# A graph layer's first aggregation by a written slot plan, with one count matrix fewer and row arithmetic on GpSimd

## The chip, the cores and the metric

One core of a Trainium2 chip. The time is device microseconds of one launch; of three runs of the kernel before, the median is 2729.93 us (2727.49 to 2730.72). Engine names as in the profile: PE is TensorE, DVE VectorE, ACT ScalarE, POOL GpSimd, SP SyncE; PEld is PE's load of weights.

## The reference

Two residual blocks over 6250 nodes with 256 features, each on the normed input. The first is two graph convolutions, the second a graph attention that routes to four experts. The change lies in the first block's first layer (and moves one tile group in its second):

```python
def _gcn_layer(src, dst, h, W, b):            # 100000 edges, sorted by dst
    ones = jnp.ones(src.shape[0], dtype=h.dtype)
    deg_out = jnp.clip(segment_sum(ones, src, num_segments=6250), 1.0)
    deg_in = jnp.clip(segment_sum(ones, dst, num_segments=6250), 1.0)
    h = h * (deg_out ** (-0.5))[:, None]
    agg = segment_sum(h[src], dst, num_segments=6250)
    return (agg * (deg_in ** (-0.5))[:, None]) @ W + b

h = relu(_gcn_layer(src, dst, layernorm(x), W1, b1))
x = x + _gcn_layer(src, dst, h, W2, b2)
x = x + ffn(layernorm(x)[None], ...)[0]       # attention over 131072 edges, 4 experts
```

## The kernel before, in words

The nodes stand in 49 tiles of 128 (`NT`), the edges in 784 tiles of 128 (`EC`), in the order of their destination. The destinations crowd at the low nodes, so a tile there covers few of them and later tiles cover more. The kernel runs in blocks one after the other: `prologue`, `aggregate1`, `transform`, `aggregate2`, `finish_nodes`, and then the attention.

`prologue` norms x into `x_sb`, counts the out-degrees by one-hots (DVE makes them, L483, PE multiplies them, L627), writes the scaled x to a table in HBM (`table1`, SP, L426) and works out, on DVE, per tile where its window of destinations begins (L512 to L533: one row of 348 numbers) and each edge's place in it (L542 on). A matmul spreads the row over the partitions (`ps_win`). POOL clears two buffers in it, `agg` (L446) and the count buffers in `big` (L449).

`aggregate1` sums the messages in two ways.

- *Groups.* The tiles from `TD` on are taken four at a time (`GT`). POOL gathers each tile's 128 source rows from the table (L848, one indirect DMA a tile, into one of `SETS` = 4 message buffers), ACT makes the one-hots of the destinations (L815, L822), PE multiplies (`message_sums`, L709), and DVE adds the result into `agg` at the window (L895). One group is one turn of the loop over k on every engine, called a slot below.
- *Count matrices.* For the first `TD` tiles no message is gathered. They are divided into nine ranges (`BOUNDS`, counted from 0 here). Three tiles a slot get one-hots of source and destination from DVE (L864, L865); PE turns them into small blocks of counts, a *unit* of one to three tiles (L932, four PSUM banks `ps_unit`), and DVE adds each unit into a count buffer (L878). There are two buffers, `a_buf`, used in turn: range a uses buffer a mod 2. When a range is built, SP stores the buffer to HBM for layer two (`a_tab`, L797, 3136 KB), PE multiplies it with `x_sb` in 98 matmuls into `ps_apply` (L950, 25 in each of four slots, `RATE`), DVE adds that to `agg`, and ACT clears the buffer for the range after next (L835), five turns of ACT's own loop after the slot of the last matmuls. The first addition of a range waits for that clearing (`cleared`).

Beside that, the in-degrees are counted in 98 chunks of eight tiles (L885 on DVE, L958 on PE), one and two in turn in slots 1 to 48, the rest after slot 106.

Nothing schedules this but the order in which the code is written: in a turn k PE does the units of k, the sums of k, the slot's matmuls of a count matrix and its degree chunks. DVE does the one-hots for the units of k + 1, the addition of sums k - 1, the additions of the units of k, and degree one-hots. ACT makes the first half of the one-hots of group k + 1, once the sums of k - 3 are done, then the second half of group k.

`transform` multiplies by W1. `aggregate2` gathers and sums the same groups again (L1147) and reads the nine count matrices back (L1099) for 9 x 98 matmuls (L1241).

Of the kernel before, what the change touches and what calls it, by code (L numbers as in the profile page):

```python
# [35 lines left out]
ND = 10  # L36
NDC = NT * ND
BOUNDS = (0, 105, 150, 183, 210, 234, 258, 279, 297, 316)
NA = len(BOUNDS) - 1
TRIPLES, PAIRS = BOUNDS[1], BOUNDS[2]  # L40
TD = BOUNDS[-1]
GG = (EC - TD) // GT
assert TD + GG * GT == EC


def dense_units():

    units, slots = [], []
    for t in range(0, TD, 3):
        sizes = (3,) if t < TRIPLES else (2, 1) if t < PAIRS else (1,) * min(3, TD - t)  # L50
        slots.append(range(len(units), len(units) + len(sizes)))
        for n in sizes:
            units.append((t, n))
            t += n
    return units, slots


UNITS, UNIT_SLOTS = dense_units()
NU = len(UNITS)
FIRST_UNIT = [next(u for u, (t, _) in enumerate(UNITS) if t == b) for b in BOUNDS[:-1]]  # L60
LAST_UNIT = [u - 1 for u in FIRST_UNIT[1:]] + [NU - 1]
RANGE_OF = [sum(t >= b for b in BOUNDS[1:]) for t, _ in UNITS]
BUILT_IN = [next(k for k, us in enumerate(UNIT_SLOTS) if u in us) for u in LAST_UNIT]
ROW_OFF = GG + NU
# [35 lines left out]
def program(nc, x, src, src_rest, dst, dst_rest, w1, b1, w2, b2, w_gat, att_src, att_dst, b_gat,  # L100
# [9 lines left out]
    with ExitStack() as top:  # L110
# [38 lines left out]
        with ExitStack() as nodes:  # L149
            x_sb = sb("x_sb", [P, NT, D], F32, nodes)  # L150
            with ExitStack() as gnn:
                def gb(name, shape, dt=F32):
# [11 lines left out]
                    nrel=gb("nrel", [P, GG * GT]),  # L164
                    dst_hi=gb("dst_hi", [P, EC], BF16),
                    dst_lo=gb("dst_lo", [P, EC], BF16),
                    iota_nd=gb("iota_nd", [P, NDC], F16),
# [205 lines left out]
def prologue(g, src, src_rest, dst, dst_rest):  # L373
# [3 lines left out]
    with ExitStack() as c:  # L377
        def sb(name, shape, dt=F32):
# [6 lines left out]
        rel = sb("rel", [P, EC])  # L385
        tmp = sb("tmp_f", [P, EC])
# [20 lines left out]
                 "sum", "mean", "var", "sd", "deg", "sdeg", "ab", "ta", "tv", "tst", "far", "farall")  # L407
# [23 lines left out]
        def _(pool):  # L431
# [10 lines left out]
            nc.gpsimd.iota(g["big"][:, 0:NDC], pattern=[[1, NDC]], base=0, channel_multiplier=0,  # L442
                           allow_small_or_imprecise_dtypes=True).then_inc(S["iota2"], 1)
            pool.wait_ge(S["iota2"], 5)
            nc.gpsimd.tensor_copy(g["iota_nd"][:, :], g["big"][:, 0:NDC]).then_inc(S["iota2"], 1)
            nc.gpsimd.memset(g["agg"][:, :, :], 0.0).then_inc(S["clear"], 1)  # L446
            pool.wait_ge(S["iota2"], 6)
            pool.wait_ge(S["var"], NT)
            nc.gpsimd.memset(g["big"][:, 0:2 * ABUF], 0.0).then_inc(S["clear"], 1)  # L449
# [5 lines left out]
        def _(dve):  # L455
# [10 lines left out]
            v.tensor_copy(iota_t[:, :, :], iota[:, :].unsqueeze(2).to_broadcast([P, P, HT]))  # L466
            dve.wait_ge(S["src"], 32)
# [41 lines left out]

            dve.wait_ge(S["dst"], 32)  # L510
            keys(dst_i, g["dst_hi"][:, :], g["dst_lo"][:, :])
            step(v.tensor_copy(dst_left[:, :], dst_i[:, :]))  # L512

            first = dst_left[0:1, :]
            unit = row_f[:, GG:ROW_OFF]
            n3, n2 = TRIPLES // 3, (PAIRS - TRIPLES) // 3
            v.tensor_copy(row_f[:, 0:GG], first[:, TD:EC:GT])
            v.tensor_copy(unit[:, 0:n3], first[:, 0:TRIPLES:3])
            v.tensor_copy(unit[:, n3:n3 + 2 * n2:2], first[:, TRIPLES:PAIRS:3])
            v.tensor_copy(unit[:, n3 + 1:n3 + 2 * n2:2], first[:, TRIPLES + 2:PAIRS:3])  # L520
            step(v.tensor_copy(unit[:, n3 + 2 * n2:NU], first[:, PAIRS:TD]))
            step(v.tensor_scalar(row_f[:, :], row_f[:, :], 0.0, float(N - 1), ALU.max, ALU.min))

            for a, b in zip(FIRST_UNIT, LAST_UNIT):
                last = v.tensor_scalar(off[:, a:b + 1], unit[:, a:b + 1], unit[:, a:a + 1], float(P - ND),
                                       ALU.subtract, ALU.min)
            step(last)
            step(v.tensor_scalar(off[:, :], off[:, :], 0.0, None, ALU.max))
            for a, b in zip(FIRST_UNIT, LAST_UNIT):
                v.tensor_scalar(row_b[:, GG + a:GG + b + 1], off[:, a:b + 1], unit[:, a:a + 1], None, ALU.add)  # L530
            v.tensor_copy(row_i[:, 0:ROW_OFF], row_f[:, :])
            v.tensor_copy(row_i[:, ROW_OFF:ROW_OFF + NU], off[:, :])
            step(v.tensor_copy(row_b[:, 0:GG], row_f[:, 0:GG]))  # L533
            dve.sem_inc(S["keys"], 1)
            dve.wait_ge(S["win"], 1)

            def relative(tiles, size, taken, units):

                at = lambda a: a[:, tiles].rearrange("p (u t) -> p u t", t=size)[:, :, taken]
                n = taken.stop - taken.start  # L540
                count = (tiles.stop - tiles.start) // size
                return v.tensor_tensor(at(rel), at(dst_left), ps_win[:, units].unsqueeze(2).to_broadcast([P, count, n]),  # L542
                                       ALU.subtract)
            relative(slice(TD, EC), GT, slice(0, GT), slice(0, GG))
            relative(slice(0, TRIPLES), 3, slice(0, 3), slice(GG, GG + n3))
            relative(slice(TRIPLES, PAIRS), 3, slice(0, 2), slice(GG + n3, GG + n3 + 2 * n2, 2))
            relative(slice(TRIPLES, PAIRS), 3, slice(2, 3), slice(GG + n3 + 1, GG + n3 + 2 * n2, 2))
# [156 lines left out]
def message_sums(t_, msg, oh, ps):  # L704
# [6 lines left out]
    return last  # L711


RATE = 25
APPLIED_IN = []
for _a, _k in enumerate(BUILT_IN):
    _first = max(_k + 1, APPLIED_IN[-1][-1] + 1 if APPLIED_IN else 0)
    APPLIED_IN.append(range(_first, _first + -(-NT * DC // RATE)))
# [20 lines left out]


HIST_IN = hist_slots()


def aggregate1(g):

# [1565 lines left out]
```

## Time and profile before

| | us |
|---|---|
| median of 3 runs | 2729.93 |
| the profiled execution | 2725.23 |
| its span | 2723.6 |
| PE busy | 2144.9 (79%) |
| POOL busy | 1768.5 (65%) |
| DVE busy | 1558.4 (57%) |
| ACT busy | 1254.3 (46%) |

The span runs from the first to the last instruction; the profiled execution's time has 1.6 us around it. Busy time is the union of an engine's instructions; a POOL gather counts as busy only while its descriptors are made, and the 0.3 us between two of them show as "issue". The granted clock of PE over the span is 0.933 of the full one. What a change in one block is worth is read from that block's stretch, which the rows below give.

### The profile page before, as it was taken

To read this page: it belongs to the slowest core of one execution; us is meant where nothing else is said; L and a number is where in the kernel's file an instruction comes from. 1 tells how busy PE (TensorE), PEld (TensorE's weight loads), DVE (VectorE), ACT (ScalarE), POOL (GpSimd) and SP (SyncE) were. 2 spreads that over 40 slices of the span, in tenths; PEclk is the share of its full clock that TensorE was granted. 3 is DMA by queue.
4 is the path that set the end of the run, shared out by engine and by line. 5 is a ranking of instruction groups with operands and counts; after the bars stand their busy time and mean duration, and the time that the engine had idled before them with its cause. 6 is when DMAs were issued, how large, how long until landed. Compare 5 with 4: busy or idle time off the path is not lost. (4 is left out here: it accounts for less than half of the span.)

```text
span 2723.6 us, 55048 instructions
## 1 busy us (share of the span) xinstructions
PE 2144.9 (79%) x17096; PEld 1972.5 (72%) x17096; DVE 1558.4 (57%) x4590; ACT 1254.3 (46%) x2904; POOL 1768.5 (65%) x1796
## 2 busy tenths in 40 slices
PE   6567799999997999996556948888888888888810
PEld 6556688888896999995555838877777777787710
DVE  8867667656544656667213644555555555455477
ACT  6343334435325433333332526666666666666621
POOL 2177767766541777777774047777777777777737
PEclk9999899999998999998778969999999999999955
DMA  3233424545435566655333352222222222111157
GB/s 106 94 94 101 150 82 149 190 141 184 137 116 178 176 196 185 193 166 178 104 105 95 117 40 36 36 37 36 35 34 36 37 36 35 23 10 9 10 192 274
DMA packets 193244, 282.73 MB, mean 104 GB/s; under 512 B 76550, under 2 KB 147652, under 8 KB 191940
## 3 DMA queue, kind: packets, MB, share of 16 engines
q0 software_dynamic: 73776, 146.90, 21.0%
q1 hardware_dynamic: 79720, 121.58, 14.2%
q10 hardware_dynamic: 39596, 12.35, 1.9%
q8 instruction: 81, 1.33, 0.2%
q14 instruction: 71, 0.58, 0.1%
HBM read 206.43 MB, written 74.25 MB: 103 GB/s over the span
## 5 line engine op out<-in xcount | busy, mean ns | idle before, releaser
L1751 POOL DMA_INDIRECT nrow<-node_tab,eidx x792 | 749.6, 946 | 264.3 <-issue 241.1
L709 PE MATMUL ps_agg<-oh,msg 128*128 128x128 f32 x3744 | 521.0, 298 | 188.9 <-DMA msg<-table,src_i 177.1
L709 PEld LDWEIGHTS ps_agg<-oh,msg 128*128 128x128 f32 x3744 | 495.8, 212 | 223.1 <-issue 174.9
L848 POOL DMA_INDIRECT msg<-table,src_i x468 | 456.8, 976 | 213.5 <-issue 131.8
L1147 POOL DMA_INDIRECT msg<-table,src_i x468 | 459.1, 981 | 204.7 <-issue 139.5
L2034 PE MATMUL ps_ey<-big,ehid 128*128 128x256 f32 x1568 | 381.8, 387 | 130.2 <-DVE y_keep L1910 130.1
L2034 PEld LDWEIGHTS ps_ey<-big,ehid 128*128 128x128 f32 x1568 | 284.7, 191 | 177.7 <-issue 115.1
L2026 PE MATMUL ps_eh<-agg,big 128*128 (+1 forms) x3136 | 396.2, 280 | 1.8 <-ACT ehid L1799 1.8
L2026 PEld LDWEIGHTS ps_eh<-agg,big 128*128 128x128 f32 x3136 | 377.3, 194 | 16.2 <-ACT ehid L1799 2.2
L815 ACT ACTIVATE oh<-iota,nrel 128x128 f32<-128x128 f32 x468 | 149.4, 390 | 416.8 <-PE ps_agg L709 404.8
L1119 ACT ACTIVATE oh<-iota,nrel 128x128 f32<-128x128 f32 x468 | 149.4, 390 | 364.8 <-PE ps_agg L709 358.5
L1799 ACT ACTIVATE ehid<-ps_eh,big 128x128 f32<-128x128 f32 x784 | 223.9, 369 | 88.7 <-PE ps_ey L2034 87.5
L878 DVE TENSOR_TENSOR big<-big,ps_unit 128x490 f32 x231 | 154.2, 668 | 134.4 <-PE ps_unit L932 89.2
L1799 ACT ACT_TABLE_LOAD x98 | 125.7, 1283 | 220.9 <-PE ps_ey L2034 112.9
L1862 DVE TENSOR_REDUCE edest<-ps_ead 128x64 f32<-128x192 f32 x99 | 35.4, 358 | 320.5 <-DMA nrow<-node_tab,eidx 315.5
L1241 PE MATMUL ps_apply<-big,x_sb 128*128 128x128 f32 x1764 | 208.1, 275 | 0.7
L1241 PEld LDWEIGHTS ps_apply<-big,x_sb 128*128 128x128 f32 x1764 | 202.0, 192 | 2.0 <-DVE agg L1203 2.0
L950 PE MATMUL ps_apply<-big,x_sb 128*128 128x128 f32 x1764 | 203.4, 275 | 0.0
L950 PEld LDWEIGHTS ps_apply<-big,x_sb 128*128 128x128 f32 x1764 | 200.5, 193 | 0.0
L1203 DVE TENSOR_TENSOR agg<-agg,ps_agg 128x256 f32 x117 | 49.4, 422 | 236.2 <-PE ps_agg L709 189.5
L1853 DVE TENSOR_SCALAR eoh<-iota_bf,big 128x128 bf16<-128x128 bf16 x792 | 139.6, 281 | 0.3 <-issue 0.3
L1899 DVE TENSOR_TENSOR sums<-sums,ps_es 60x128 f32 x198 | 55.3, 280 | 133.9 <-DVE sums L1899 82.6
(262 smaller groups left out, 3071.8 us busy)
## 6 DMA issues: line engine op xcount, KB each, us to landing
a_tab<-big SPq DMA_DIRECT2D x9, 3136.0 KB
big<-a_tab SPq DMA_DIRECT2D x63, 448.0 KB, 3.6
yx_dram<-y_keep SPq DMA_DIRECT2D x144, 128.0 KB
msg<-table,src_i POOLq DMA_INDIRECT x936, 2.9
nrow<-node_tab,eidx POOLq DMA_INDIRECT x792
table<-x_sb SPq DMA_DIRECT2D x14, 896.0 KB, 4.1
agg<-yx_dram SPq DMA_DIRECT2D x6, 1920.0 KB, 10.6
yx_dram<-x_sb SPq DMA_DIRECT2D x7, 896.0 KB, 4.1
```

Source lines behind the costliest of these rows:

```text
L709: last = t_.matmul(ps[:, h * WIN:(h + 1) * WIN], msg[:, t, h * P:(h + 1) * P], oh[:, t, :], start=(t == 0), stop=(t == GT - 1), skip_group ...
L815: last = A.activation(oh[s][:, t, :], iota[:, :], ACT.Abs, bias=g["nrel"][:, k * GT + t:k * GT + t + 1])
L848: nc.gpsimd.indirect_dma_start(msg[s][:, t, :], None, g["table1"], bass.IndirectOffsetOnAxis(ap=g["src_i"][:, at:at + 1], axis=0)).then_in ...
L878: v.tensor_tensor(to, to, ps_unit[u % 4][:, 0:NDC].rearrange("p (h n) -> p h n", n=ND), ALU.add).then_inc(dadded, 1)
L950: last = t_.matmul(ps_apply[:, h * P:(h + 1) * P], x_sb[:, blk, h * P:(h + 1) * P], a_buf[a % 2][:, blk, :], start=(blk == 0), stop=(blk = ...
L1119: last = A.activation(oh[s][:, t, :], iota[:, :], ACT.Abs, bias=g["nrel"][:, k * GT + t:k * GT + t + 1])
L1147: nc.gpsimd.indirect_dma_start(msg[s][:, t, :], None, g["table2"], bass.IndirectOffsetOnAxis(ap=g["src_i"][:, at:at + 1], axis=0)).then_in ...
L1241: last = t_.matmul(ps_apply[h][:, 0:P], x_sb[:, blk, h * P:(h + 1) * P], ring[n % RING][:, j, :], start=(blk == 0), stop=(blk == NT - 1))
L1751: nc.gpsimd.indirect_dma_start(nrow[s][:, t, :], None, node_tab, bass.IndirectOffsetOnAxis(ap=idx[s][:, t:t + 1], axis=0)).then_inc(done, 16)
L1799: last = A.activation(hid[e % 2][:, f, :], ps_h[e % 2][:, f * P:(f + 1) * P], ACT.Gelu, bias=b1[:, e * FC + f:e * FC + f + 1])
L2026: last = mm(ps_h[e % 2][:, f * P:(f + 1) * P], w1[:, h, e, f * P:(f + 1) * P], xt[:, h, bass.ds(tile * P, P)], start=(h == 0), stop=(h == ...
L2034: last = mm(ps_y[e % 2][:, 0:D], hid[e % 2][:, f, :], w2[:, e, f, :], start=(f == 0), stop=(f == FC - 1), skip_group_check=True)
```

## The change

*Ranges.* The bounds move a little, each range has its own width of block (`SPANS`, 8 to 10 columns a node tile where it was 10 everywhere), and layer one multiplies the first eight matrices only (`NA1`). The ninth range's 16 tiles are gathered as groups in layer one (122 groups for 117) and their matrix is still built and stored, for layer two, which has 118 groups (`G2`).

*Slots.* `plan_layer1` fixes what each slot does by adding up a cost of PE and DVE work: a step of three tiles is built if its buffer is free, then as many of a matrix's matmuls as fit (about ten, over ten slots, instead of 25 over four), then degree chunks. A buffer counts as free two slots after its matrix's last matmuls (`k + 2`). ACT's clearing keeps its place, `APPLY_END[a] + 5`.

*Degrees.* The operands of L958 change places: 49 columns of weights and 128 moving, and one transposition at the end.

*Prologue.* The row arithmetic goes to POOL, between its two clearings; five small instructions go to DVE's start; the far-test on DVE is written in fewer passes.

```diff
-BOUNDS = (0, 105, 150, 183, 210, 234, 258, 279, 297, 316)
+BOUNDS = (0, 105, 150, 183, 210, 234, 257, 279, 296, 312)
+SPANS = (9, 9, 8, 8, 9, 9, 9, 10, 10)
+NA1 = 8
...
+def plan_layer1():
...
+    for k in range(G1):
+        pe, dve = 2.0, 0.42
+        if step < len(STEPS_OF_UNITS):
+            a, _, n, us = STEPS_OF_UNITS[step]
+            if a in closed or free[a % 2] <= k:
...
+                build[k] = step
+                pe += 0.3 * n
+                dve += 0.61 * n + 0.67 * len(us)
...
+        if current is not None:
+            n = min(MMS - done, int((5.2 - pe) / 0.23))
+            apply[k] = (current, done, done + n)
...
+            if done == MMS:
+                free[current % 2] = k + 2
+                current = None
+        while k and chunk < NHC and dve + 1.05 <= 5.05 and pe + 0.5 <= 5.5:
+            chunk += 1
...
-            clear_at = {APPLIED_IN[a][-1] + 5: a for a in range(NA - 2)}
+            clear_at = {APPLY_END[a] + 5: a for a in range(NA - 2)}
...
-                        last = t_.matmul(ps_deg[:, 0:NT], oh_lo[n % 2][:, :, t], oh_hi[n % 2][:, :, t],
+                        last = t_.matmul(ps_deg[0:NT, 0:P], oh_hi[n % 2][:, :, t], oh_lo[n % 2][:, :, t],
...
+            pool.wait_ge(S["dst"], 32)
+            step(p.tensor_copy(dst_left[:, :], dst_i[:, :]))
...
+            step(p.tensor_copy(row_b[:, 0:G1], row_f[:, 0:G1]))
+            pool.sem_inc(S["keys"], 1)
+
             pool.wait_ge(S["var"], NT)
-            nc.gpsimd.memset(g["big"][:, 0:2 * ABUF], 0.0).then_inc(S["clear"], 1)
+            p.memset(g["big"][:, 0:2 * ABUF], 0.0).then_inc(S["clear"], 1)
```

What the plan gives: matrix 0 in slots 35 to 44, matrix 1 in 50 to 59, and the next six end in slots 70, 80, 90, 100, 109 and 118. Ranges 3 to 8 begin in slots 61, 72, 82, 92, 102 and 111, each two after the end of the matrix that had their buffer. Two degree chunks stand in each of slots 1 to 34, 24 stand behind slot 60, in lots of three and four at 70, 80, 90 and 100.

Three places in the order. First PE where matrix 2 begins, before (slots 61 and 62):

```order
L932 MATMUL ps_unit_1<-ohd_1,ohs_1 128x490 [waits dadded_1] x2
L709 MATMUL ps_agg_1<-oh_1,msg_1 128x128 [waits gathered1_1,added_1,goh_1]
L709 MATMUL ps_agg_1<-oh_1,msg_1 128x128 x7
L950 MATMUL ps_apply<-big,x_sb 128x128 [waits added_1,dadded_1]
L950 MATMUL ps_apply<-big,x_sb 128x128 x24
L932 MATMUL ps_unit_1<-ohd_1,ohs_1 128x490 [waits dadded_1,doh_1]
```

and now, in the same slots:

```order
L991 MATMUL ps_apply<-big,x_sb 128x128 [waits added_1,dadded_1]
L991 MATMUL ps_apply<-big,x_sb 128x128 x9
L975 MATMUL ps_unit_1<-ohd_1,ohs_1 128x392 [waits dadded_1,doh_1]
L975 MATMUL ps_unit_1<-ohd_1,ohs_1 128x392 [waits dadded_1] x2
L773 MATMUL ps_agg_1<-oh_1,msg_1 128x128 [waits gathered2_1,added_1,goh_1]
L773 MATMUL ps_agg_1<-oh_1,msg_1 128x128 x7
L991 MATMUL ps_apply<-big,x_sb 128x128 x10
```

Ten matmuls stand between the sums of a group and the units of the next, where there were 25; the second and third unit still wait for DVE's additions (`dadded`) ahead of the next sums.

Second ACT at the second clearing, of the buffer of range 1 for range 3, before (the number behind `oh` is the group modulo 4: the clearing stands behind group 58, and range 3 begins in slot 61):

```order
L815 ACTIVATE oh3_1<-iota,nrel 128x128 [waits summed_1]
L815 ACTIVATE oh3_1<-iota,nrel 128x128 x3
L822 ACTIVATE oh2_1<-oh2_1,one 128x512 [waits gabs_1]
L835 ACTIVATE big<-one 128x6272 [waits stored_1,applied_1]
L815 ACTIVATE oh0_1<-iota,nrel 128x128 [waits summed_1]
```

and now (behind group 64, range 3 still beginning in slot 61):

```order
L850 ACTIVATE oh1_1<-iota,nrel 128x128 [waits summed_1]
L850 ACTIVATE oh1_1<-iota,nrel 128x128 x3
L857 ACTIVATE oh0_1<-oh0_1,one 128x512 [waits gabs_1]
L870 ACTIVATE big<-one 128x6272 [waits stored_1,applied_1]
L850 ACTIVATE oh2_1<-iota,nrel 128x128 [waits summed_1]
```

The clearing has moved from three groups ahead of the range to three behind its first. The row ahead of it that waits for `summed_1` is the one-hot of group 65, and that waits for the sums of group 61.

Third POOL's prologue, before:

```order
L445 CAST iota_nd<-big 128x490 [waits s_iota2]
L446 MEMSET agg 128x12800
L449 MEMSET big 128x12544 [waits s_var,s_iota2]
L452 ISA
L452 ISA far_max<-far_max 128x1 [waits s_far]
```

and now, the first and the last of what stands between the two clearings:

```order
L500 MEMSET agg 128x12800
L505 CAST dst_left<-dst_i 128x784 [waits s_dst]
L509 COPY row_f<-dst_left 1x122 [waits s_pch]
```

```order
L523 CAST nodes_buf<-row_f 1x349
L524 CAST nodes_buf<-off 1x227
L525 COPY row_b<-row_f 1x122
L529 MEMSET big 128x12544 [waits s_pch,s_var]
```

29 instructions stand between the clearing of `agg` and that of the count buffers.

## Rows read from the trace of the kernel before

**Rows 1.** Busy time by stretch (us, count in brackets): layer one in three parts.
```profile
core 0: us, PE busy (x) PEld busy (x) DVE busy (x) ACT busy (x) POOL busy (x), PEclk, DMA share, GB/s
139.00:328.00 189.00, 142.94 (x1076) 122.32 (x1076) 132.47 (x395) 72.51 (x194) 144.59 (x145) 0.95 0.36 106
328.00:484.00 156.00, 134.03 (x1075) 122.07 (x1076) 104.67 (x291) 59.95 (x134) 106.19 (x110) 0.96 0.42 130
484.00:815.00 331.00, 309.07 (x2582) 288.80 (x2581) 189.22 (x501) 124.30 (x266) 206.06 (x215) 0.99 0.47 155
```

**Rows 2.** POOL's gathers: by line, by stretch, and waits (total, times, longest).
```profile
L848 POOL DMA_INDIRECT msg<-table,src_i x468: 940/946/1471, 139.6 to 806.4; - x156
...
139.50:322.50 183.00, 140.40 (x140) 0.94 0.35 101
471.80:502.40 30.60, 23.30 (x24) 1.00 0.62 209
...
POOL msg L848 <- PE ps_agg L709: 1.2, 4, 0.3
...
POOL msg L848 <- PE ps_agg L709: 77.9, 31, 6.6
...
L1147 POOL DMA_INDIRECT msg<-table,src_i x468: 942/946/2113, 869.9 to 1470.2; - x156
```

**Rows 3.** Timeline of PE (start us, us), 345 to 356.
```profile
345.59 1.69 PE L958 MATMUL ps_in<-ohhi,ohlo 128*128 128x49 bf16 x16
347.10 0.80 PE L932 MATMUL ps_unit<-ohd,ohs 128*128 128x490 bf16 x3
347.74 1.95 PE L709 MATMUL ps_agg<-oh,msg 128*128 128x128 f32 x16
349.52 5.75 PE L950 MATMUL ps_apply<-big,x_sb 128*128 128x128 f32 x50
355.11 0.92 PE L958 MATMUL ps_in<-ohhi,ohlo 128*128 128x49 bf16 x8
```

**Rows 4.** Timeline of all engines, 704 to 714: the last clearing before.
```profile
704.14 1.95 PE L709 MATMUL ps_agg<-oh,msg 128*128 128x128 f32 x16
...
706.12 1.28 ACT L815 ACTIVATE oh<-iota,nrel 128x128 f32<-128x128 f32 x4 [2.19 <-PE ps_agg L709]
...
707.92 5.42 ACT L835 ACTIVATE big<-one 128x6272 f32<-128x6272 f32 x1
...
709.74 4.52 PE L950 MATMUL ps_apply<-big,x_sb 128*128 128x128 f32 x39
...
713.47 0.67 DVE L878 TENSOR_TENSOR big<-big,ps_unit 128x490 f32 x1 [3.37 <-ACT big L835]
```

**Rows 5.** Timelines of SP and PE, 322 to 346: the first store.
```profile
324.16 0.33 SPq L797 DMA_DIRECT2D a_tab<-big  x1
...
335.89 3.75 PE L709 MATMUL ps_agg<-oh,msg 128*128 128x128 f32 x16 [8.27 <-DMA msg<-table,src_i]
```

**Rows 6.** Timeline of the prologue, and the table's stores (KB each, us to landing).
```profile
4.33 10.76 POOL L446 MEMSET agg<- 128x12800 f32 x1
...
6.87 8.64 DVE L471 TENSOR_SCALAR key_i<-src_i 128x784 int32<-128x784 int32 x1 [3.81 <-DMA src_i<-in_src_rest]
...
113.15 14.12 SPq L426 DMA_DIRECT2D table<-x_sb  x7
...
118.20 0.57 DVE L512 CAST dst_left<-dst_i 128x784 f32<-128x784 int32 x1
...
125.19 1.23 DVE L542 TENSOR_TENSOR rel<-dst_left,ps_win 128x468 f32<-128x468 f32 x5 [1.67 <-PE ps_win L635]
...
138.12 0.15 DVE L580 TENSOR_SCALAR odd_row<-far 128x1 f32<-128x1 f32 x1
...
table<-x_sb SPq DMA_DIRECT2D x14, 896.0 KB, 4.1
```

**Rows 7.** One line by duration (ns min/median/max) and timeline, at the kernel's end.
```profile
L2146 POOL TENSOR_TENSOR y_keep<-y_keep x13: 1260/1437/17362, 2632.4 to 2715.4; - x8, 128x512 f32<-128x512 f32 x5
...
2630.89 18.31 DVE L2270 SCALAR_TENSOR_TENSOR agg<-agg,r_gate 128x256 f32<-128x256 f32 x36 [0.49 <-DVE r_gate L2257]
```

More of the change, by code:

```diff
@@ L34 @@
 WIN = P
-ND = 10
-NDC = NT * ND
-BOUNDS = (0, 105, 150, 183, 210, 234, 258, 279, 297, 316)
-NA = len(BOUNDS) - 1
+BOUNDS = (0, 105, 150, 183, 210, 234, 257, 279, 296, 312)
+SPANS = (9, 9, 8, 8, 9, 9, 9, 10, 10)
+NA = len(SPANS)
+NA1 = 8
 TRIPLES, PAIRS = BOUNDS[1], BOUNDS[2]
-TD = BOUNDS[-1]
-GG = (EC - TD) // GT
-assert TD + GG * GT == EC
+T1, TD = BOUNDS[NA1], BOUNDS[NA]
+G1, G2 = (EC - T1) // GT, (EC - TD) // GT
+assert T1 + G1 * GT == EC and TD + G2 * GT == EC
+NDMAX = max(SPANS)
 def dense_units():
[L48 to L55, printed above, removed]
@@ L58 @@
-UNITS, UNIT_SLOTS = dense_units()
+    units, steps, ranges = [], [], []
+    for a in range(NA):
+        for t in range(BOUNDS[a], BOUNDS[a + 1], 3):
+            n = min(3, BOUNDS[a + 1] - t)
+            sizes = (n,) if a == 0 else (min(2, n),) + (1,) * (n - 2) if a == 1 else (1,) * n
+            steps.append((a, t, n, range(len(units), len(units) + len(sizes))))
+            for m in sizes:
+                units.append((t, m))
+                ranges.append(a)
+                t += m
+    return units, steps, ranges
@@ L65 @@
+BUILD_IN, APPLY_IN, HIST_IN = plan_layer1()
+APPLY_END = {a: k for k, (a, _, m) in APPLY_IN.items() if m == MMS}
 PIECE = 7
@@ L518, in _ @@
[L518 to L534, printed above, removed]
@@ L841, in _ @@
         def _(pool):
-            for k in range(GG):
+            for k in range(G1):
                 s = k % SETS
@@ L939, in _ @@
                 message_sums(t_, msg[s], oh[s], ps[k % 2]).then_inc(summed, 1)
-                for a, slots in enumerate(APPLIED_IN):
-                    if k not in slots:
-                        continue
-                    if k == slots[0]:
+                if k in APPLY_IN:
+                    a, first, end = APPLY_IN[k]
+                    if first == 0:
                         pe.wait_ge(dadded, LAST_UNIT[a] + 1)
@@ L946, in _ @@
                             pe.wait_ge(added, apply_no(a - 1))
-                    at = (k - slots[0]) * RATE
-                    for m in range(at, min(at + RATE, NT * DC)):
+                    for m in range(first, end):
                         h, blk = divmod(m, NT)
@@ L1132, in _ @@
                          ACT.Copy, scale=0.0).then_inc(cleared, 1)
-            for k in range(1, GG):
-                if k + 1 < GG:
+            for k in range(1, G2):
+                if k + 1 < G2:
                     absolute(k + 1)
@@ L1140, in _ @@
         def _(pool):
-            for k in range(GG):
+            for k in range(G2):
                 s = k % SETS
@@ L1221, in _ @@
             turn = 0
-            for k in range(GG):
+            for k in range(G2):
                 s = k % SETS
```

269 lines of the change are left out of this document (154 added, 115 removed).

## The prediction

> **What bounds the kernel now.** I read the profile from the stages down to single waits. The busy time by stretch comes first [rows 1]: the first aggregation runs from 139 to 815 us and has three characters. In its first 35 groups (to 328) PE is busy for 143 of 189 us and DVE for 132, so neither is the limit. In groups 35 to 60 (to 484) PE is busy for 134 of 156, and from group 61 on for 309 of 331, which is 93%. The reader should see that the share of the whole span hides this: the first third is not bounded by what bounds the last half.
>
> What bounds the first third is seen at the gathers [rows 2]: POOL issues 140 of them in 183.0 us, 1.307 each or 5.23 a group of four. In a later stretch where nothing holds it either, 24 take 30.6 us: 1.275 each, 5.1 a group. That is POOL's floor. POOL's waits for PE stand beside it: 1.2 us up to 328, and 77.9 after. So groups 0 to 34 run at POOL's pace, and the last half at PE's. Layer two is at POOL's pace too: first to last gather 600.3 us for 467 steps, 5.14 a group.
>
> Then PE's prices, from a timeline in which PE never waits, start to start [rows 3]. Sixteen matmuls of the degree count take 1.51 us (345.59 to 347.10), so a chunk of eight costs 0.755. Three tiles of count blocks take 0.64 (347.10 to 347.74), 0.21 for 490 columns. The sixteen instructions of one group's message sums take 1.78 (347.74 to 349.52), and fifty instructions of a count matrix, which are 25 matmuls, 5.59 (349.52 to 355.11), 0.112 each.
>
> **The change part by part.**
> *Prologue.* The row arithmetic leaves DVE: from the cast of the destinations at 118.20 to the first instruction behind the broadcast at 125.19, 7.0 us [rows 6]. The five odd-row instructions (the last at 138.12, 0.15 long) go to the front, where DVE waits 3.8 us for its indices anyway. DVE would be done near 131. What is late next is the table: its seven stores are issued until 127.3 (113.15 + 14.12) and one lands after 4.1, so about 131.4; with the exit I put the block's end at 133.5 (an estimate), against 138.3 now. That is -4.8 at best. On the other side stand 29 new instructions on POOL, which no row shows at this size. From above: if they all held DVE as the memset at 4.33 held the shift at 6.87 (8.64 us), at 0.25 each (an estimate, somewhat above the 0.15 of a one-column DVE instruction) they would cost 7.3; from below nothing, since DVE waits on PE in this loop. I take 1.8: **-3**.
>
> *Groups 0 to 34.* Two chunks of the degree count in each, where there were one and a half. POOL sets the pace, so nothing is gained; if the chunks are what makes 5.23 of 5.10 here, a third more of them costs at most another 4.6. I take **0**.
>
> *Groups 35 to 60.* Before, four groups in a row carry 25 matmuls of a matrix each, 8 us of PE each (1.78 + 5.59 + 0.6), while POOL brings a group in 5.1; now ten groups carry ten each: 1.78 + 20 x 0.112 + 3 x 0.2 = 4.6. PE is then below POOL, and 26 groups take 26 x 5.1 = 132.6. A store of a matrix delays the gathers behind it: PE waits 8.27 us for messages at 335.89 with the store issued at 324.16 [rows 5]. The first of these is in the stretch now as before; the second found PE behind before and cost nothing, and will find it waiting now. Between 0 and 8.3 of it stays at group 61; I take 4. So 136.6 against 156.0: **-19.4**.
>
> *Groups 61 to the end.* PE's work, counted: 61 groups x 1.78 = 108.6; six matrices x 196 instructions x 0.112 = 131.5 (the ninth is gone); 129 tiles of count blocks x 0.185 (0.21 by 8, 9 or 10 of 10 spans) = 23.9; 24 chunks x 0.755 = 18.1. The chunks' matmuls turn round (49 columns of weights, 128 moving); if a moving column costs what a packed one of the unit does, a chunk is 0.44 (8 x 0.21 x 128 / 490), and I keep the 0.755 of the nearest row, which has the same arrays. Joins of 0.07 a group: 4.3. Together 286.4, below POOL's 61 x 5.1 = 311.
>
> But the plan adds a wait. A count buffer is reused by the range after next, which may now start two groups after the matrix's last matmuls; ACT's clearing of it still stands five groups after them in ACT's order, three groups behind the unit that needs it. ACT can be at most three groups ahead of PE, so for ranges three to eight the clearing starts only when the sums of the new range's first group are done. The trace has the weaker form of this at 704 [rows 4]: sums end at 706.09, ACT makes one more one-hot, clears from 707.92 to 713.34, and DVE's addition ends at 714.14, 8.05 after the sums. There DVE waits 3.37. In the change everything is one group later on ACT's side: queued behind the waiting addition on DVE are the two other additions of the group and the next one-hots, and PE's second unit of the following group waits for the first of them. After its sums PE still has ten matmuls of a matrix and one unit, 2.3 us; then it waits 5.8, and 0.6 more for the next addition: 6.4, six times, 38.4. After an idle wait of 8.27 the same sixteen instructions took 3.75 instead of 1.95 [rows 5], so each stall may cost between 0 and 1.8 more; 0.9 x 6 = 5.4. Sum 330.2 against 331.0: **-0.8**. The lost matrix and the better spreading are thus given back by the stalls.
>
> *Layer two.* 118 groups for 117, at POOL's pace: 600.3 / 467 x 4 = **+5.1**. Its nine matrices stay.
>
> Sum: -3 - 19.4 - 0.8 + 5.1 = -18.1. The profiled execution took 2725.2 us (span 2723.6 and 1.6 around it), so 2707.1; the median of the runs is 4.7 above that execution, so **2712**.
>
> **The rivals.**
> *The stalls do not reach the end.* PE has no row that shows it idle for ACT's clearing: in the weaker case it went on with 39 matmul instructions from 709.74 [rows 4]. If the units can be waited for without holding PE, groups 61 to 121 fall to POOL's floor of 311 and the 4 us of the store go too: -3 - 23.4 - 19.9 + 5.1 = -41, **2689**. Against it: ten matmuls last 2.2 us, not 5.6, and the additions are in PE's order.
>
> *The prologue is held up by the shared port.* A POOL addition that takes 1.44 us in the median (1.26 at least) once took 17.36, while DVE ran 36 and more instructions with two inputs without a pause [rows 7]. DVE's count loop is made of such instructions. If the 29 steps get through only in its pauses, the clearing of the count buffers, 10.8 us long like the memset at 4.33, slides from where it hides today to behind 110, where DVE runs the kind of instruction that the memset at 4.33 held for 8.64. Then the prologue ends 7 later than today instead of 3 earlier: -18.1 + 10 = -8.2, **2722**. Against it: DVE does pause for PE in every round, and the steps are short.
> The Trainium skill's page "SBUF — State Buffer", section "Who interferes with whom", says just this: a DVE instruction with two SBUF inputs keeps out a GpSimd instruction that reads SBUF, and the one that comes second waits for the other's end. By that rule the trace's 17.36 agrees, and the prologue would go this way if the pauses are too few.
>
> *Slower: the whole of DVE's wait falls on PE.* DVE is ready about 0.9 after the sums of the group before, one group (4.7) earlier, and waits until 7.25 after the next sums: 11.0. If PE cannot use that time, because its sums and matmuls are held as well, each transition costs 11.6 instead of 6.4, six times: +31, so -18.1 + 31 = +13, **2743**. It decides from 9.4 a transition on. For it: the ACT, DVE and PE chain is closed, and one wait for messages at 335.89 shows how PE stands still. Against it: PE worked through the wait at 709.74.
>
> **How the numbers follow.** The forecast has 0.50, with its own range 2698 to 2727 (chunks at 0.44: -7; half rate 0 or 1.8: 5 either way; groups 0 to 34: +4.6; the store: 4 either way; prologue 2 less or more). The floor case has 0.17, the port 0.20, the long stall 0.13. The range is 2690 to 2738: it leaves out half of the floor case and half of the long stall. A difference of 0.2%, 5.5 us, is what this kernel's measurement can tell. Faster by more than that: nine tenths of the forecast, all of the floor and half of the port case, 0.72. Within it: 0.14, slower 0.14.
>
> **What would show it.** In the changed profile: no wait of POOL for PE before group 61, and 5.1 to 5.3 us a group up to there; from then on six waits of DVE for ACT's clearing of about 11 us, each with PE idle for 5 to 7 on DVE's additions; between them groups of under 5.1 us. Layer two one group longer and otherwise alike. The first gather at 135 to 138 instead of 139.6; POOL's clearing of the count buffers before 105. The prediction is wrong if PE's idle waits for DVE at the range changes are under 2 us or over 9, if groups 35 to 60 take more than 145 us, or if the first gather is later than 141.

## The result and the profile after

The changed kernel takes 2796.35 us (median of its four runs, the best 2794.59) against 2730.32 for the kernel before on the same chip: a ratio of 1.0242, 95% interval [1.0221, 1.0262]. It is 2.4% slower, and the forecast of 2712 was wrong, in sign too. One of the four runs took 4462 us and is left out of the ratio (the median of the other three is 2795.45). The profiled execution took 2797.25 (span 2795.6), 72.0 more than that of before.

The stretches come first. The table answers to [rows 1], with the cuts at the first gather and where DVE has taken its last step ahead of the additions of groups 34, 60 and 121, the last (the additions themselves end 0.4 to 1.4 us later). The columns are those of [rows 1].

```profile
136.10:378.55 242.45, 235.60 (x1199) 178.95 (x1200) 139.06 (x427) 71.44 (x192) 150.74 (x153) 0.88 0.30 88
378.55:505.10 126.55, 122.68 (x957) 111.36 (x956) 84.64 (x257) 54.99 (x133) 95.09 (x101) 0.99 0.46 145
505.10:877.89 372.79, 335.77 (x2464) 307.57 (x2463) 178.61 (x496) 140.30 (x292) 228.05 (x236) 0.91 0.44 146
```

In the kernel before, whose last group is 116, the same points lie at 139.56, 327.60, 482.57 and 815.07. So:

| stretch | before | after | difference | forecast |
|---|---|---|---|---|
| to the first gather | 139.6 | 136.1 | -3.5 | -3 |
| groups 0 to 34 | 188.0 | 242.4 | +54.4 | 0 |
| groups 35 to 60 | 155.0 | 126.6 | -28.4 | -19.4 |
| groups 61 to the end | 332.5 | 372.8 | +40.3 | -0.8 |
| all that follows | 1908.5 | 1917.7 | +9.2 | +5.1 |

The loss has two addresses: the first third, where the forecast had nothing, and the last half, where it had a draw. PE was busy for 143 of 189 us in the first third [rows 1]; now it is for 235.6 of 242.5. PE has become the bound where POOL was. One group of instructions of the page says by what (busy us, mean ns of one):

```profile
L999 PE MATMUL ps_in<-ohlo,ohhi 128*49 128x128 bf16 x784 | 190.2, 409 | 3.2 <-DVE ohhi L923 3.2
```

and three rows of the waits say who suffers (total, times, longest):

```profile
POOL msg L883 <- PE ps_agg L773: 123.9, 48, 8.2
DVE big L916 <- ACT big L870: 76.9, 6, 14.3
PE ps_unit L975 <- DVE big L916: 37.3, 14, 5.7
```

Of POOL's 123.9 us this much falls between 136 and 378, in the first third:

```profile
POOL msg L883 <- PE ps_agg L773: 53.2, 26, 2.8
```

Two things are new. The degree count's 784 matmuls keep PE busy for 190 us, and POOL waits for PE for 53.2 us in the first third, where it waited 1.2 [rows 2]; later on it waits about as long as before (73.4 against 77.9). And DVE waits six times for ACT's clearing, 12.8 us on average, where the forecast had about 11. The timeline of PE in the first third, to be laid beside [rows 3] (start us, us):

```profile
237.70 0.73 PE L975 MATMUL ps_unit<-ohd,ohs 128*128 128x441 bf16 x3
238.27 1.95 PE L773 MATMUL ps_agg<-oh,msg 128*128 128x128 f32 x16
240.18 3.86 PE L999 MATMUL ps_in<-ohlo,ohhi 128*49 128x128 bf16 x16
243.97 1.28 PE L975 MATMUL ps_unit<-ohd,ohs 128*128 128x441 bf16 x3
245.05 2.58 PE L773 MATMUL ps_agg<-oh,msg 128*128 128x128 f32 x16
247.56 3.86 PE L999 MATMUL ps_in<-ohlo,ohhi 128*49 128x128 bf16 x16
```

Sixteen degree matmuls now last 3.79 us from start to start (240.18 to 243.97) where they lasted 1.51 [rows 3]: a chunk of eight costs 1.90, not 0.755. There is a second price in the same rows. The three count tiles behind them take 1.28 instead of 0.73, the sums 2.58 instead of 1.95. The granted clock has fallen by then (stretches of 2 us; the last three columns are granted clock, DMA share and GB/s):

```profile
240.00:242.00 2.00, 2.00 (x10) 1.46 (x10) 2.00 (x9) 1.74 (x5) 1.20 (x2) 1.00 0.06 25
242.00:244.00 2.00, 2.00 (x10) 1.20 (x9) 0.55 (x2) 0.15 (x1) 1.70 (x2) 0.73 0.44 121
244.00:246.00 2.00, 2.00 (x9) 1.54 (x9) 0.54 (x2) 0.00 (x0) 0.99 (x2) 0.50 0.24 76
246.00:248.00 2.00, 2.00 (x15) 1.86 (x15) 2.00 (x7) 0.33 (x2) 0.10 (x1) 0.91 0.23 66
```

PE has no idle moment in these 8 us, and still the clock falls to its lower level, 1.2 GHz, behind the sixteen matmuls of 240.18. From 224 to 261 it does so in every second group. A group at the full clock lasts 6.27 us (233.91 to 240.18), one with the fall 7.38 (240.18 to 247.56): together 6.83 on average, and 34 groups of that against 5.23 before are the +54. Of that, 35 would be there at the full clock too (34 x 1.04); the other 19 are the fallen clock.

### The profile page after: what moved, and what is told of

It reads as the page before. It is cut to its first block and busy times, and to the rows that moved or that the text cites. A ratio compares the mean times of both kernels' runs of the same rounds, so it can differ in the third digit from the quotient of the medians.

```text
span 2795.6 us, 54904 instructions
## 1 busy us (share of the span) xinstructions
PE 2255.5 (81%) x16993; PEld 2039.0 (73%) x16993; DVE 1529.7 (55%) x4564; ACT 1266.0 (45%) x2934; POOL 1819.2 (65%) x1849
## 5 line engine op out<-in xcount | busy, mean ns | idle before, releaser
L773 PE MATMUL ps_agg<-oh,msg 128*128 128x128 f32 x3840 | 546.7, 303 | 140.0 <-DMA msg<-table,src_i 128.1
L773 PEld LDWEIGHTS ps_agg<-oh,msg 128*128 128x128 f32 x3840 | 527.8, 217 | 169.1 <-issue 134.0
L883 POOL DMA_INDIRECT msg<-table,src_i x488 | 473.9, 971 | 263.9 <-issue 134.1
L1192 POOL DMA_INDIRECT msg<-table,src_i x472 | 461.3, 977 | 207.8 <-issue 140.1
L850 ACT ACTIVATE oh<-iota,nrel 128x128 f32<-128x128 f32 x488 | 155.8, 390 | 466.9 <-PE ps_agg L773 459.8
L1164 ACT ACTIVATE oh<-iota,nrel 128x128 f32<-128x128 f32 x472 | 150.6, 390 | 366.3 <-PE ps_agg L773 360.1
L916 DVE TENSOR_TENSOR big<-big,ps_unit 128x441 f32 (+2 forms) x227 | 138.1, 608 | 260.7 <-PE ps_unit L975 151.9
L1286 PE MATMUL ps_apply<-big,x_sb 128*128 128x128 f32 x1764 | 208.0, 275 | 0.9 <-DVE agg L1248 0.5
L1286 PEld LDWEIGHTS ps_apply<-big,x_sb 128*128 128x128 f32 x1764 | 202.0, 192 | 2.1 <-DVE agg L1248 2.1
L999 PE MATMUL ps_in<-ohlo,ohhi 128*49 128x128 bf16 x784 | 190.2, 409 | 3.2 <-DVE ohhi L923 3.2
L991 PE MATMUL ps_apply<-big,x_sb 128*128 128x128 f32 x1568 | 192.2, 279 | 0.0
L991 PEld LDWEIGHTS ps_apply<-big,x_sb 128*128 128x128 f32 x1568 | 186.6, 197 | 0.0
L999 PEld LDWEIGHTS ps_in<-ohlo,ohhi 128*49 128x49 bf16 x784 | 127.1, 169 | 49.0 <-DVE ohhi L923 6.4
```

The source lines that it names most:

```text
L773: last = t_.matmul(ps[:, h * WIN:(h + 1) * WIN], msg[:, t, h * P:(h + 1) * P], oh[:, t, :], start=(t == 0), stop=(t == GT - 1), skip_group ...
L850: last = A.activation(oh[s][:, t, :], iota[:, :], ACT.Abs, bias=g["nrel"][:, k * GT + t:k * GT + t + 1])
L883: nc.gpsimd.indirect_dma_start(msg[s][:, t, :], None, g["table1"], bass.IndirectOffsetOnAxis(ap=g["src_i"][:, at:at + 1], axis=0)).then_in ...
L991: last = t_.matmul(ps_apply[:, h * P:(h + 1) * P], x_sb[:, blk, h * P:(h + 1) * P], a_buf[a % 2][:, blk, :], start=(blk == 0), stop=(blk = ...
L999: last = t_.matmul(ps_deg[0:NT, 0:P], oh_hi[n % 2][:, :, t], oh_lo[n % 2][:, :, t], start=(n == 0 and t == 0), stop=(n == NHC - 1 and t == ...
L1164: last = A.activation(oh[s][:, t, :], iota[:, :], ACT.Abs, bias=g["nrel"][:, (k + GS) * GT + t:(k + GS) * GT + t + 1])
```

## The experiments

Theory S: the turned operands cost it, because PE streams 128 moving columns that lie 16 bytes apart, where it streamed 49 (the one-hots hold the eight tiles' values of a column next to each other, two bytes each). Theory W: the clearing of a count buffer, five groups behind the matrix in ACT's order, stops PE at the range changes. Rival P: the fixed plan itself is too tight, and the chunks only fill PE's waits.

**1. The operands turned back.**

```diff
-last = t_.matmul(ps_deg[0:NT, 0:P], oh_hi[n % 2][:, :, t], oh_lo[n % 2][:, :, t],
+last = t_.matmul(ps_deg[:, 0:NT], oh_lo[n % 2][:, :, t], oh_hi[n % 2][:, :, t],
...
-    t_.transpose(ps_deg[:, 0:NT], degree_rows, g["ident"][0:NT, 0:NT]).then_inc(s_turned, 1)
```

> The changed kernel with one edit: the degree count's matmuls take their operands as in the kernel before (128 columns of weights, 49 moving), and the transposition goes. Theory S: a chunk of eight took 1.9 us in the change because it streams 128 columns that lie 16 bytes apart instead of 49; turned back it takes 0.755 again. Groups 0 to 34 then fall from 6.83 to 5.2-5.3 us each (-54), the 24 chunks of the last half take 24 x 1.15 = 27 less, of which 20 to 27 show; the six waits of DVE for ACT's clearing stay at 11 to 14 us. Time 2712 to 2728. Rival P: the fixed plan and its late clearing cost it and the chunks only fill PE's waits; then 2775 to 2797.

Measured: 2723.33 us, a ratio of 0.9981 [0.9971, 0.9992] to before. This one edit takes 71 us off the changed kernel (1.0242 against 0.9981 of the kernel before), and what is left of the change is a gain of 0.2%. Its stretches:

```profile
136.05:328.09 192.04, 160.54 (x1209) 142.09 (x1210) 141.88 (x427) 71.61 (x192) 148.48 (x144) 0.90 0.35 104
328.09:462.88 134.79, 117.12 (x949) 110.48 (x947) 84.12 (x256) 54.92 (x133) 102.15 (x108) 0.94 0.46 146
462.88:802.13 339.25, 300.66 (x2463) 286.89 (x2462) 178.54 (x495) 140.37 (x292) 229.16 (x237) 0.93 0.49 161
```

The first stretch loses 50 us and the last 34, the middle one takes 8 more; PE's busy time in the first falls from 235.6 to 160.5. P falls. That it is the operands' turn is shown; whether it is the number of columns or their distance is asked in experiment 3.

**2. The turn alone, in the kernel before.** The same line, turned the other way, and the transposition once behind the last group.

```diff
-last = t_.matmul(ps_deg[:, 0:NT], oh_lo[n % 2][:, :, t], oh_hi[n % 2][:, :, t],
+last = t_.matmul(ps_deg[0:NT, 0:P], oh_hi[n % 2][:, :, t], oh_lo[n % 2][:, :, t],
```

> The kernel before, changed in one thing: the degree count's matmuls of the first aggregation are turned round as in the change (49 columns of weights, 128 moving 16 bytes apart) and the sums are transposed once at the end. Theory S: 98 chunks take 1.14 us more each. Of the 51 in groups 0 to 34 most hides, since PE waits for messages there (+4 to +12); the 21 in groups 35 to 48 cost +7 to +20, and the 26 behind the last count tile, where PE is late, +20 to +30. Time 2760 to 2792. Rival P (the cost belongs to the new plan, two chunks in every slot with the units between them): 2728 to 2745.

Measured: 2800.8 us, 1.0279 [1.0251, 1.0307]: +75.9, as much as the change lost, with none of its plan. It is more than expected. Groups 0 to 34 took 18.5 more, where 4 to 12 were expected, groups 35 to 60 took 16.9 (7 to 20), and behind group 60 it was 38 (20 to 30). The first and the last of these stretches:

```profile
139.69:346.26 206.57, 200.44 (x1072) 151.56 (x1073) 129.96 (x393) 71.63 (x192) 152.93 (x153) 0.95 0.35 100
518.10:888.59 370.49, 351.34 (x2589) 316.46 (x2588) 191.96 (x507) 124.58 (x266) 207.87 (x216) 0.94 0.42 140
```

At the full clock two groups with three chunks take 10.95 us of PE there (235.16 to 246.11), 5.48 a group and thus more than POOL's 5.23: by that estimate the longer chunks make 9 of the 18.5 (35 x 0.25). The rest goes to the falls of the clock, which the expectation did not count. The granted clock was no lower than in the kernel before (0.95 in both [rows 1]), but there PE waited for messages and the falls cost nothing; here PE sets the pace. Behind group 60 it was lower, 0.94 for 0.99.

**3. The moving columns side by side.** Everything as in the change, but the 128 columns are read without steps, and in two further runs at steps of 4 and 8 bytes.

```diff
-oh_lo[n % 2][:, :, t],
+oh_lo[n % 2][:, :, :].rearrange("p n t -> p (n t)")[:, t * P:(t + 1) * P],
```

> The changed kernel, still with 49 columns of weights and 128 moving, but the 128 moving columns are read next to each other (the same buffer read flat; the degree counts are then not those of the reference, all else is). Theory S (it is the 16-byte step from one moving column to the next that costs 1.9 ns a column): a chunk takes 0.4 to 0.7 us and the time is 2705 to 2725, at or below that of the operands turned back. Rival C (it is the number of moving columns, or the output on 49 partitions, however the columns lie): a chunk stays at 1.9 and the time at 2790 to 2800.

> The changed kernel, with the 128 moving columns of each degree matmul 4 bytes apart in the same buffer (16 in the change; the degrees are not those of the reference). Sixteen matmuls take 3.79 us at 16 bytes and 1.60 side by side. Theory L (what costs is each new 16 bytes that the operand reaches, so 4 bytes apart is a quarter of them): 1.6 to 1.8 us for sixteen, time 2718 to 2728. Theory N (any column that isn't next to the last costs the same): 3.8 and 2790 to 2800.

> As the run with 4 bytes, with the columns 8 bytes apart. Theory L: half as many new 16 bytes, so about half of 3.79, 1.9 to 2.1 us for sixteen, time 2720 to 2732. Theory N: 3.8 and 2790 to 2800.

Measured: 2724.31 us side by side (0.9984 [0.9972, 0.9997]); one run each gave 2717.8 at 4 bytes and 2721.2 at 8. PE's timelines, side by side:

```profile
237.92 1.67 PE L999 MATMUL ps_in<-ohlo,ohhi 128*49 128x128 bf16 x16
239.52 0.73 PE L975 MATMUL ps_unit<-ohd,ohs 128*128 128x441 bf16 x3
```

at 4 bytes:

```profile
236.37 1.67 PE L999 MATMUL ps_in<-ohlo,ohhi 128*49 128x128 bf16 x16
237.97 0.73 PE L975 MATMUL ps_unit<-ohd,ohs 128*128 128x441 bf16 x3
```

and at 8 bytes:

```profile
239.40 2.08 PE L999 MATMUL ps_in<-ohlo,ohhi 128*49 128x128 bf16 x16
241.42 0.73 PE L975 MATMUL ps_unit<-ohd,ohs 128*128 128x441 bf16 x3
```

Start to start, sixteen take 1.60, 1.60, 2.02, and in the change 3.79. S holds: it is the step and not the 128 columns, nor the output on 49 partitions. From 8 to 16 bytes, where the operand reaches twice as many pieces of 16 bytes, the time nearly doubles; the theory that any gap costs the same falls. At 16 bytes that is 3.79 / (16 x 128) = 1.85 ns a column. The expectation of 0.4 to 0.7 us a chunk side by side was a miss: it is 0.80, so something else holds at 0.100 a matmul. The 49 columns of weights still lie 16 bytes apart in all three runs; with weights side by side no run was made here, so they stand as a candidate.

**4. What is under that.** With the operands turned back, first the 49 moving columns side by side, then the 128 columns of weights too.

```diff
-last = t_.matmul(ps_deg[:, 0:NT], oh_lo[n % 2][:, :, t], oh_hi[n % 2][:, :, t],
+last = t_.matmul(ps_deg[:, 0:NT], oh_lo[n % 2][:, :, t],
+                 oh_hi[n % 2][:, :, :].rearrange("p n t -> p (n t)")[:, t * NT:(t + 1) * NT],
```

In the second run `oh_lo` is read flat in the same way, `[:, t * P:(t + 1) * P]`.

> The changed kernel with the operands turned back (128 columns of weights, 49 moving), the 49 moving columns read side by side instead of 16 bytes apart (the degrees are not those of the reference). Sixteen took 1.49 us with 16 bytes. If the 49 columns' steps set that (49 at 1.85 ns are 0.091 a matmul): 0.8 to 1.2 us for sixteen. If it is a least time for any such matmul, or the weights: 1.45 to 1.65. The time stays at 2715 to 2728 either way, since PE waits for messages in groups 0 to 34.

> As the run with 49 columns side by side, with the 128 columns of weights read side by side too. If the weights' 16-byte steps set the pace that is left: sixteen fall below the run before's by a fifth or more, to 0.6 to 1.2 us. If not: the same within 0.1 us. Time 2715 to 2728.

One run each: 2711.0 and 2713.8 us, both somewhat under the expected 2715 to 2728. PE's timeline with the moving columns side by side:

```profile
239.63 1.10 PE L996 MATMUL ps_in<-ohhi,ohlo 128*128 128x49 bf16 x16
240.58 0.72 PE L972 MATMUL ps_unit<-ohd,ohs 128*128 128x441 bf16 x3
```

and with both:

```profile
246.03 0.58 PE L996 MATMUL ps_in<-ohhi,ohlo 128*128 128x49 bf16 x16
246.45 0.72 PE L972 MATMUL ps_unit<-ohd,ohs 128*128 128x441 bf16 x3
```

Sixteen take 0.95 and 0.42 us, where 49 columns at 16 bytes took 1.49 to 1.51; the 0.42 lies below the 0.6 to 1.2 that were expected if the weights' steps matter. So steps cost on both sides, first those of the moving columns and, once these lie side by side, those of the weights. And the 0.755 that the prediction kept was itself the price of 49 stepped columns: 1.51 / (16 x 49) = 1.93 ns each, the figure of the change to 4%.

The rows also show that a load of 128 stepped columns of weights fits into 0.059 us (0.95 / 16), while with 49 stepped columns of weights no matmul came below 0.100. The Trainium skill's page "TensorE: Matmul & The Clock Gate", section "Weight-path perf modes — Fast Weight Load (FWL) and DoubleRow", says that the fast weight load is on only for 128 columns of a type other than FP32; these rows agree, and by that rule the turn gives up the fast load as well. That it is this which holds at 0.100, no run here separates from the steps of the 49 weights or from a least time of another kind.

**5. The clearing sooner,** alone and with the operands turned back.

```diff
-clear_at = {APPLY_END[a] + 5: a for a in range(NA - 2)}
+clear_at = {APPLY_END[a] + 2: a for a in range(NA - 2)}
```

> The changed kernel with ACT's clearing of a count buffer two groups after the matrix's last matmuls in ACT's order, not five. Theory W (the late clearing costs PE about 6 us at each of six range changes, and this reaches the end): DVE's six waits fall from about 13 to about 5 us, PE's for its additions to under 2, and the time falls by 25 to 38, to 2758 to 2772. Rival H (PE's wait is hidden, since the chunks and the gathers set the pace there anyway): 2788 to 2797.

> Operands turned back and the clearing two groups after. Theories S and W together: both gains add up, 2680 to 2698, below the kernel before (2730); layer one is then at the pace of POOL's gathers, about 5.1 to 5.3 a group all along. If the two are worth nothing together beyond the first alone (POOL or the ring of messages bounds it): 2708 to 2725.

> The kernel with the operands turned back, with the clearing three groups after the matrix's last matmuls in ACT's order (two: 2689.0, five: 2723.3). If each group of lateness costs the same, a third of the 34.3: 2700.5. If PE works through a short wait as at 709.74 in the kernel before and only a longer one reaches it: 2686 to 2694. Each of DVE's six waits should be 5 to 8 us.

Measured: 2748.22 alone (1.0068 [1.0046, 1.0090], 48 below the change, where 25 to 38 were expected); 2689.03 with the operands turned back (0.9853 [0.9829, 0.9876]), the best version; 2690.69 at three groups (0.9876 [0.9850, 0.9902]). A range change of the run with the operands turned back and the late clearing, all engines, shows what went:

```profile
527.90 5.41 ACT L870 ACTIVATE big<-one 128x6272 f32<-128x6272 f32 x1
...
533.44 0.62 DVE L916 TENSOR_TENSOR big<-big,ps_unit 128x441 f32 x1 [11.24 <-ACT big L870]
...
534.12 0.55 PE L972 MATMUL ps_unit<-ohd,ohs 128*128 128x441 bf16 x1 [5.63 <-DVE big L916]
...
534.93 0.55 PE L972 MATMUL ps_unit<-ohd,ohs 128*128 128x441 bf16 x1 [0.27 <-DVE big L916]
...
535.28 3.62 PE L773 MATMUL ps_agg<-oh,msg 128*128 128x128 f32 x16
```

DVE stands for 11.24 us on the clearing, PE behind it for 5.63 + 0.27, and the next sums take 3.62 instead of 1.95. With the clearing at two groups the last half, as a stretch, is

```profile
463.85:771.16 307.31, 290.82 (x2463) 280.12 (x2462) 179.67 (x495) 138.65 (x302) 228.68 (x237) 0.96 0.54 177
```

and of PE's waits for the additions in the whole run there is left

```profile
PE ps_unit L972 <- DVE big L916: 1.0, 2, 0.5
```

307.3 against 339.3, and 37.5 us of PE's waits for DVE have become 1.0. W holds, at 32 us in the stretch and 34 in the whole; a group there now lasts 5.04, the pace of POOL's gathers. With the operands still turned, where PE and not POOL sets the pace between the stalls, the same edit brings 50 in the stretch (372.8 to 322.9): PE's waits for the additions there fall from 36.3 to 1.3, and PE's busy time falls by 18 as well, at a granted clock of 0.96 for 0.91:

```profile
504.93:827.79 322.86, 317.42 (x2464) 292.28 (x2463) 180.02 (x496) 138.79 (x302) 226.24 (x235) 0.96 0.51 168
```

Two details were not foreseen. DVE's six waits did not shrink to 5 us but vanished, at three groups as well. And so the loss does not grow by a third with each group of lateness: two and three are alike, five costs 32 to 34.

**6. What is left in the first third.** The best version, but DVE makes the degree one-hots of the first two chunks alone.

```diff
+if n >= 2:
+    dve.sem_inc(hoh, 1)
+    return
 for o, key, size in ((oh_lo[s], g["dst_lo"], P), (oh_hi[s], g["dst_hi"], NT)):
```

> The kernel with the operands turned back and the clearing two groups after, but DVE makes the degree count's one-hots for the first two chunks alone; PE multiplies those again and again, so the degrees are not those of the reference. Question: what makes groups 0 to 34 take 5.36 us each from the first addition on (330.2 less 147.9 over 34) and not POOL's 5.1. Theory D (DVE's two-input one-hots delay POOL's gathers): 5.10 to 5.20, and the stretch is 5 to 9 us shorter. Rival T (the gathers themselves, or PE's work): 5.30 to 5.40.

Measured: 5.06 us a group (147.86 to 320.06 over 34), the stretch 10.2 shorter (5.10 to 5.20 and 5 to 9 were expected), 2680.6 in all, in a single run. POOL's gathers of 148 to 330 us, in the best version:

```profile
L883 POOL DMA_INDIRECT msg<-table,src_i x136 | 140.6, 1034 | 41.4 <-issue 40.2 <-PE ps_agg L773 1.2
```

and without the one-hots:

```profile
L883 POOL DMA_INDIRECT msg<-table,src_i x143 | 138.6, 969 | 43.6 <-issue 43.3 <-PE ps_agg L773 0.3
```

A gather takes 969 ns on average without DVE's one-hots beside it, 1034 with them. Rival T falls, and theory D holds as far as one run shows it: leaving the one-hots out brings the pace of 5.1. It is the 5.23 against 5.10 that the prediction left as a bound. That it is the two inputs of these instructions, and not DVE's work as such, was not tried.

**7. The prologue's row arithmetic back on DVE,** in the best version.

```diff
-step(p.tensor_scalar(row_f[:, :], row_f[:, :], 0.0, float(N - 1), ALU.max, ALU.min))
+step(v.tensor_scalar(row_f[:, :], row_f[:, :], 0.0, float(N - 1), ALU.max, ALU.min))
```

> The kernel with the operands turned back and the clearing two groups after, and the row arithmetic of the prologue back on DVE behind the keys of the destinations (the odd-row instructions stay at the front, the rest of the prologue as changed). If moving it to POOL is what brought the first gather from 139.6 to 136.1: first gather at 139 to 142 and the time 3 to 6 us longer, 2692 to 2695. If the end of the prologue was set by the table's stores: first gather at 136 to 137 and the time within 2 us of 2689.

Measured: first gather at 137.54 (136.09 with POOL), between the two cases that were expected; 2690.03 us, 1.0 above the best version, which is no difference. DVE's timeline there:

```profile
120.41 1.36 DVE L587 TENSOR_SCALAR off<-row_f 1x35 f32<-1x35 f32 x9
...
136.12 0.15 DVE L642 CAST left_i<-far_max 128x1 int32<-128x1 f32 x1
136.79 0.69 DVE L888 CAST iota_t<-iota 128x1024 bf16<-128x1024 f32 x1 [0.53 <-PEq L431]
```

and in the change POOL's and DVE's:

```profile
20.85 10.55 POOL L517 TENSOR_SCALAR off<-row_f 1x35 f32<-1x35 f32 x9
...
70.42 10.66 POOL L529 MEMSET big<- 128x12544 f32 x1 [24.01 <-ACT big L667]
...
130.56 0.15 DVE L644 CAST left_i<-far_max 128x1 int32<-128x1 f32 x1
135.34 0.69 DVE L890 CAST iota_t<-iota 128x1024 bf16<-128x1024 f32 x1 [4.62 <-PEq L431]
```

DVE ends 5.6 earlier by the move (130.56 against 136.12), but then waits 4.62 for the others of the block, so only 1.45 of the 5.6 reaches the first gather. The engine that leaves the block last in the change is SP, with the table's stores. It issues the last seven, here with the arithmetic on DVE:

```profile
113.11 14.11 SPq L480 DMA_DIRECT2D table<-x_sb  x7
```

and in the change:

```profile
114.52 14.12 SPq L480 DMA_DIRECT2D table<-x_sb  x7
```

They start 1.4 us later in the change. So does the end of DVE's count loop ahead of them (108.39 against 106.97, and 107.02 in the kernel before), and in every other run with the arithmetic on POOL the last store is issued between 128.5 and 128.7, as in the change (128.65; 127.22 here). Moving the steps to POOL thus delays DVE's count loop by 1.4 us. The two engines' instructions meet, as the durations of nine of POOL's steps show (ns min/median/max):

```profile
L517 POOL TENSOR_SCALAR off<-row_f x9: 349/1588/1718, 20.8 to 29.7; 1x35 f32<-1x35 f32 x1, 1x30 f32<-1x30 f32 x1, 1x33 f32<-1x33 f32 x1, 1x27 f32<-1x27 f32 x1
```

Of these nine and the nine like them that write `row_b`, six begin where DVE pauses and take 0.34 to 0.41 us. The other twelve begin while DVE runs one of its two-input one-hots of 1.2 us, last beyond its end, and take 1.19 to 1.75.

## Why the prediction was wrong, step by step

**The step that failed** is the price of the turned degree chunk: "if a moving column costs what a packed one of the unit does, a chunk is 0.44 [...] and I keep the 0.755 of the nearest row, which has the same arrays." It measures 1.90. The two ends, 0.44 and 0.755, were no bounds: both suppose that the price of a matmul does not go with its own stepped columns. The nearest row had the end: sixteen matmuls with 49 moving columns 16 bytes apart in 1.51 us [rows 3], by columns 0.755 x 128 / 49 = 1.97 a chunk. The packed columns of the count tiles stood beside it at 0.21 us for 490, 0.43 ns each, less than a quarter of it: the two prices said that the step matters. The Trainium skill's page "Advanced Engine Details and Errata", section "Memory Cachelines", has the rule: SBUF lines are 16 bytes, and an operand that reaches a new one at every access pays. The trace agrees at 16 bytes; that two accesses to a line absorb the latency, as the same section has it, the run at 8 bytes does not show (2.02 for sixteen, 1.60 at 4).

With 1.97, two chunks in a slot of the first third make 1.78 + 0.64 + 0.07 + 3.94 = 6.4 us of PE, above POOL's 5.23, and the forecast would have had the loss (34 x 1.2 = +41), without the clock's part. With it fell the sentence that rested on it, that POOL sets the pace of groups 0 to 34 and nothing is gained or lost there.

Of the signs that the prediction named for itself, "no wait of POOL for PE before group 61" failed at once (53.2 us of it). The three by which it would call itself wrong did not come: PE's idle waits for DVE at the range changes were 6.1 each (36.3 / 6), groups 35 to 60 took 126.6, the first gather came at 136.1. They watched the parts that it had thought about, and none watched the chunk.

**Prologue**, -3: -3.5, right in its parts too. DVE ended at 130.7 ("near 131"), then the table was late, as said, and the block ended at 135.3, which is the 133.5 of the sum and 1.8 for POOL's steps; 1.4 of that shows in experiment 7. The rival of the shared port came in kind and not in size: POOL's steps were held by DVE's two-input one-hots and ran eight times longer than on DVE (10.55 us for nine, 1.36 there), but they were through by 46 us, and the clearing of the count buffers had another wait of 24 us ahead of it and began at 70.42, where it hides.

**Groups 0 to 34**, 0 (at most +4.6): +54.4, by the failed step; with the operands turned back +4.0, inside the bound, and the one run of experiment 6 points to the mechanism that was named for it.

**Groups 35 to 60**, -19.4: -28.4, and -20.2 with the operands turned back. In the change PE came late out of the first third, POOL had its messages ready, and the stretch ran at PE's 4.87 a group, where 4.6 was worked out.

**Groups 61 to the end**, -0.8: +40.3, and +6.8 with the operands turned back. Of the sum, the stalls were right: 6 x 6.4 = 38.4 said, 36.3 to 36.5 measured in the stretch. PE's busy time was too small: 300.7 us with the operands turned back against 286.4 counted. Of these 14, 10 go with the stalls (290.8 are left with the clearing sooner), where 5.4 were set for the half rate behind them; the other 4 are work that was counted too low. So the rival in which the stalls do not reach the end falls (they cost 32), and so does the one in which the whole of DVE's 12.8 reaches PE.

**Layer two**, +5.1: from first to last gather 603.9 against 600.3, which is +3.6. The rest of the +9.2 lies behind it, in code that the change does not touch; from the end of layer one on, the profiles of the changed kernel and its variants vary between 1911.7 and 1922.1, so it is not explained further.

Sum of the steps without the turn: -18.1 said; -5.0 measured (0.9981), with the time behind the stalls, the first third and the rest behind layer one as what was missing.

## What to carry to other kernels

Price a matmul by the bytes between its columns, for the moving operand and the weights apart: before turning operands round, work out the time per column of the row at hand, and scale it by the new number of columns. An unknown cost needs a bound in which every dimension that the edit changes is scaled; "the nearest row" at another shape is not one. When a plan lets a buffer be reused sooner, the engine that clears it has to move by as many steps: five groups behind cost 34 us here, three no more than two.

## What the runs showed of the hardware

- A moving bf16 column costs 1.85 to 1.93 ns at steps of 16 bytes, 0.99 at 8 (2.02 us / 2048), and no more than 0.78 at 4 or side by side (1.60 / 2048, where something else may hold).
- TensorE's granted clock can fall to 1.2 GHz while PE shows no idle time: in the change behind sixteen stepped matmuls, in every second group from 224 to 261 us; that made 6.27 us a group into 7.38. Why it falls is open. With the same columns side by side the granted clock of the same stretch was 1.00, though PE idled in it for messages, but with both operands of the degree count side by side (experiment 4) it was as low as in the change (0.85 for 0.86), at PE busy for 27 of 37 us:

```profile
224.00:261.00 37.00, 26.96 (x253) 22.01 (x252) 30.43 (x90) 13.23 (x35) 28.32 (x29) 0.85 0.35 101
```

- Sixteen matmuls of 128 columns of weights at steps of 16 bytes and 49 moving ones side by side took 0.95 us, with the weights side by side too 0.42.
- Nine one-row instructions took 10.55 us on POOL and 1.36 on DVE; on POOL one took 0.34 to 0.41 where DVE paused and 1.19 to 1.75 where it began beside a two-input instruction of DVE. Moving them there delayed DVE by 1.4 us.
- With DVE's degree one-hots beside them POOL's gathers took 1034 ns on average, without them 969 (one run), 0.3 us a group.
